# A top-k threshold search that counts above a floor, with one accumulating operation per round in place of two operations

### What does this kernel compute?

```python
k = int(CAPACITY_FACTOR * N / E)          # 256 rows for each of 8 experts
xf = x.reshape(N, D)                      # 2048 x 256
route_prob = softmax(xf @ Ws + bs, axis=-1).T      # 8 x 2048
route_vals, routes = top_k(route_prob, k)
xin = xf[routes]
h = gelu(einsum('ekd,edf->ekf', xin, W1) + b1[:, None, :])
out = einsum('ekf,efd->ekd', h, W2) + b2[:, None, :]
out = out * route_vals[..., None]
final = zeros((N, D)).at[routes.reshape(-1)].add(out.reshape(-1, D))
```

### What does the change do?

The three trial values of a round are no longer built. The floor, all that is known of the threshold so far, is made in one operation on the sums: each sum is compared with 255.5, multiplied by what it is worth in that round, and added up, with the old floor as a fourth element whose count is always large enough. VectorE then compares `key - floor` with constants. ScalarE compares a key that it has moved by the round's constant one round earlier, with the floor as its bias. Behind the search the marks are summed as they are made, so TensorE's offsets no longer wait for the scan; two copies out of PSUM (`offs`, `list_sb`) and one wait are gone. The row index is a sum of two entries, one of which is already multiplied by 128.

```diff
@@ pool_constants
-            for b in range(4):
-                g.tensor_copy(steps_f[:, :, b], trials_f[:, :, 1])
-            g.tensor_scalar(steps_f[:, :, 4], trials_f[:, :, 1], -1.0, None, ALU.mult)
-            order(g.memset(turned[:], 1.0))
-            g.memset(turned[:, 4:5], -1.0)
-            g.tensor_scalar(blk_half[:], blk_ones[:], 0.5, None, ALU.mult).then_inc(consts_ready, 1)
+                g.tensor_scalar(trials_f[:, part, 3], trials_f[:, part, 2], unit / 2, None, ALU.subtract)
+            for b in range(3):
+                g.tensor_copy(floors[:, :, b], trials_f[:, :, 0])
+            g.tensor_scalar(blk_half[:], blk_ones[:], -0.5, None, ALU.mult).then_inc(consts_ready, 1)
@@ dve_part3
+            v.memset(cnt[:, 3:4], float(P))
...
-            tried, searched = trials_f[:, 0], high[:]
+            searched = high[:]
             for r in range(SEARCHES):
-                for b in range(1, 3):
-                    ins = v.tensor_scalar(flags_all[:, b - 1], searched, tried[:, b:b + 1], None, ALU.is_ge, ALU.add,
-                                          accum_out=cnt[:, b - 1:b])
+                for b in range(2):
+                    if r in (0, HIGH_ROUNDS):
+                        ins = v.tensor_scalar(flags_all[:, b], searched, trials_f[:, r, b:b + 1], None, ALU.is_ge, ALU.add,
+                                              accum_out=cnt[:, b:b + 1])
+                    else:
+                        ins = v.scalar_tensor_tensor(out=flags_all[:, b], in0=searched, scalar=floors[:, r, 3:4],
+                                                     in1=trials_f[:, r, b:b + 1].to_broadcast([P, P]), op0=ALU.subtract,
+                                                     op1=ALU.is_ge, accum_out=cnt[:, b:b + 1])
                 ins.then_inc(count_ready, 1)
...
-                if not new and r not in (0, HIGH_ROUNDS):
-                    v.scalar_tensor_tensor(out=base[:], in0=turned[:], scalar=trial[:, 0:1], in1=trials_f[:, r + 1],
-                                           op0=ALU.mult, op1=ALU.add)
-                known = trials_f[:, r + 1] if r in (0, HIGH_ROUNDS) else base[:]
                 dve.wait_ge(count_full, r + 1)
-                order(v.tensor_scalar(flags[:], banks[1][:, 0:3], CAP - 0.5, None, ALU.is_ge, ALU.add,
-                                      accum_out=reached[:]))
-                step = trials_f[:, r, 1:2]
-                if not new:
-                    v.scalar_tensor_tensor(out=trial[:], in0=steps_f[:, r], scalar=reached[:], in1=known,
-                                           op0=ALU.mult, op1=ALU.add).then_inc(tried_ready, 1)
-                    dve.wait_ge(tried_ready, r + 2)
-                    tried = trial
-                else:
-                    order(v.scalar_tensor_tensor(out=thr[:], in0=step, scalar=reached[:], in1=tried[:, 0:1],
-                                                 op0=ALU.mult, op1=ALU.add))
...
+                floor_to = (thr[:, 0:1] if r + 1 == HIGH_ROUNDS else thr[:, 1:2] if r + 1 == SEARCHES else
+                            floors[:, r + 1, 3:4])
+                floor = v.scalar_tensor_tensor(out=flags[:], in0=banks[1][:, 0:4], scalar=CAP - 0.5, in1=floors[:, r],
+                                               op0=ALU.is_ge, op1=ALU.mult, accum_out=floor_to)
+                if r + 1 in (HIGH_ROUNDS, SEARCHES):
+                    order(floor)
...
+                if r + 1 < SEARCHES:
+                    floor.then_inc(tried_ready, 1)
                     dve.wait_ge(tried_ready, r + 2)
...
-            v.tensor_scalar(taken[:, 0], keys[:], t_f, None, ALU.is_gt)
-            order(v.tensor_scalar(taken[:, 1], keys[:], t_f, None, ALU.is_equal))
+            v.tensor_scalar(taken[:, 0], keys[:], t_f, None, ALU.is_gt, ALU.add, accum_out=cnt[:, 0:1])
+            v.tensor_scalar(taken[:, 1], keys[:], t_f, None, ALU.is_equal, ALU.add,
+                            accum_out=cnt[:, 1:2]).then_inc(totals_ready, 1)
+            dve.wait_ge(totals_ready, 1)
             order(v.tensor_tensor_scan(flat3(ranks[:]), flat3(ones_f[:]), flat3(taken[:]), 0.0, ALU.mult, ALU.add))
-            v.tensor_copy(cnt[:, 0:2], ranks[:, :, P - 1]).then_inc(ranks_ready, 1)
             dve.wait_ge(offsets_full, 1)
-            order(v.tensor_copy(offs[:, 0:2], banks[1][:, 8:10]))
             for k in range(2):
-                ins = v.scalar_tensor_tensor(out=ranks[:, k], in0=ranks[:, k], scalar=offs[:, k:k + 1], in1=taken[:, k],
-                                             op0=ALU.add, op1=ALU.mult)
+                ins = v.scalar_tensor_tensor(out=ranks[:, k], in0=ranks[:, k], scalar=banks[1][:, 8 + k:9 + k],
+                                             in1=taken[:, k], op0=ALU.add, op1=ALU.mult)
...
-            order(v.scalar_tensor_tensor(out=posm[:], in0=second[:], scalar=-float(P), in1=posT, op0=ALU.mult, op1=ALU.add))
+            v.scalar_tensor_tensor(out=posm[:], in0=second[:], scalar=-float(P), in1=posT, op0=ALU.mult,
+                                   op1=ALU.add).then_inc(posm_ready, 1)
@@ act_part3
             for r in range(SEARCHES):
                 act.wait_ge(tried_ready, r + 1)
-                    nc.scalar.activation(signs[:], searched[:], ACT.Sign, bias=tried[:, 4:5],
-                                         accum_out=sgn[:]).then_inc(signs_ready, 1)
+                    if r in (0, HIGH_ROUNDS):
+                        ins = nc.scalar.activation(signs[:], searched[:], ACT.Sign, bias=trials_f[:, r, 3:4], scale=-1.0,
+                                                   accum_out=sgn[:])
+                    else:
+                        ins = nc.scalar.activation(signs[:], shifted_key[:], ACT.Sign, bias=floors[:, r, 3:4],
+                                                   accum_out=sgn[:])
+                    ins.then_inc(signs_ready, 1)
+                if r + 1 not in (HIGH_ROUNDS, SEARCHES):
+                    act.wait_ge(signs_ready, r + 1)
+                    nc.scalar.activation(shifted_key[:], searched[:], ACT.Identity, bias=trials_f[:, r + 1, 3:4],
+                                         scale=-1.0).then_inc(shift_ready, 1)
+                    act.wait_ge(shift_ready, r + 1 - (r >= HIGH_ROUNDS))
@@ pe_part3
-                t.matmul(banks[1][:, 0:3], blk_ones[:], cnt[:], start=True, stop=False)
+                t.matmul(banks[1][:, 0:4], blk_ones[:], cnt[:], start=True, stop=False)
...
-            pe.wait_ge(ranks_ready, 1)
+            pe.wait_ge(totals_ready, 1)
@@ dve_part4
             def read_list(x):
-                e, s = x.n, x.slot
+                e = x.n
                 dve.wait_ge(list_full, e + 1)
-                order(v.tensor_copy(list_sb[:, s], v3(banks[5][:, 0:NH * NV], NH)))
-                v.scalar_tensor_tensor(out=idx[:, e], in0=list_sb[:, s, :, 0], scalar=float(P), in1=list_sb[:, s, :, 1],
-                                       op0=ALU.mult, op1=ALU.add).then_inc(idx_ready, 1)
-                v.tensor_reduce(gates[:, e], list_sb[:, s, :, 2:NV], AX.X, ALU.add).then_inc(gates_ready, 1)
+                lists = v3(banks[5][:, 0:NH * NV], NH)
+                with nc.allow_low_precision(reason="a row's number below 2048 is exact"):
+                    v.tensor_reduce(idx[:, e], lists[:, :, 0:2], AX.X, ALU.add).then_inc(idx_ready, 1)
+                v.tensor_reduce(gates[:, e], lists[:, :, 2:NV], AX.X, ALU.add).then_inc(gates_ready, 1)
```

More of the change, by code:

```diff
@@ L152, in build_program @@
         gates, idx = region([("gates", [P, E, NH], F32), ("idx", [P, E, NH], U32)])
-        trials_f, steps_f, turned = region([("trials_f", [P, SEARCHES, 5], F32), ("steps_f", [P, SEARCHES, 5], F32),
-                                            ("turned", [P, 5], F32)])
+        trials_f, floors = region([("trials_f", [P, SEARCHES, 4], F32), ("floors", [P, SEARCHES, 4], F32)])
+        shifted_key = region([("shifted_key", [P, P], F32)])
         blk_half, sgn, signs = region([("blk_half", [P, P], BF16), ("sgn", [P, 1], BF16), ("signs", [P, P], BF16)])
@@ L201, in build_program @@
             [("xgT_hi", [P, 2, MC, CAP], F32R), ("xgT_lo", [P, 2, MC, CAP], F32R), ("hbuf", [P, 2, 2, CAP], F32),
-             ("ybuf", [P, 2, D], F32), ("keys", [P, P], F32), ("thr", [P, 1], F32), ("trial", [P, 5], F32),
-             ("base", [P, 5], F32), ("reached", [P, 1], F32), ("flags", [P, 3], F32),
-             ("cnt", [P, 3], BF16), ("taken", [P, 2, P], F32), ("ranks", [P, 2, P], F32), ("ones_f", [P, 2, P], F32),
+             ("ybuf", [P, 2, D], F32), ("keys", [P, P], F32), ("thr", [P, 2], F32), ("flags", [P, 4], F32),
+             ("cnt", [P, 4], BF16), ("taken", [P, 2, P], F32), ("ranks", [P, 2, P], F32), ("ones_f", [P, 2, P], F32),
              ("offs", [P, 4], F32), ("vals", [P, E, NT, NV], BF16), ("vals_h", [P, E, NT, NH, NV], BF16),
-             ("posm", [P, E, NT], BF16), ("second", [P, E, NT], F32), ("list_sb", [P, 2, NH, NV], F32),
+             ("posm", [P, E, NT], BF16), ("second", [P, E, NT], F32),
```

(57 more changed lines are left out.)

2 lines of the change are left out of this document (removed).

### What did one profiled run look like?

How to read it: one execution, slowest core, us unless ns; L and a number is a source line. 1 busy time by engine, 2 the same in 40 slices (tenths; PEclk the granted TensorE clock), 3 DMA queues, 4 the chain that set the end, 5 groups by cost and what they waited for, 6 DMA issues and landing times.

```text
span 370.1 us, 6439 instructions
## 1 busy us (share of the span) xinstructions
PE 319.9 (86%) x2346; PEld 288.5 (78%) x2346; DVE 287.2 (78%) x659; ACT 184.1 (50%) x357; POOL 195.2 (53%) x247
## 2 busy tenths in 40 slices
PE   8889998899979999999999861116999999999991
PEld 7767886675569999999999851005999999999991
DVE  3898887948888988888888727787588699799850
ACT  2677554555545556775675432362317456652230
POOL 3787889713223468778878766003405515533222
PEclk9999999999999999999999985555999999999998
DMA  7950000000000306306215237001149657612222
GB/s 248 392 192 1 2 0 2 0 0 3 0 2 14 129 29 186 128 16 200 74 70 184 66 121 270 0 1 28 58 127 267 168 193 217 171 16 43 30 30 28
DMA packets 24047, 34.29 MB, mean 93 GB/s; under 512 B 1784, under 2 KB 20560, under 8 KB 23888
## 3 DMA queue, kind: packets, MB, share of 16 engines
q1 hardware_dynamic: 20112, 29.36, 23.7%
q0 software_dynamic: 3072, 4.20, 6.3%
q10 hardware_dynamic: 832, 0.32, 0.4%
HBM read 27.58 MB, written 6.29 MB: 92 GB/s over the span
## 4 chain that ended last, share of the span: by engine, by line
PE 69%; DVE 15%; POOL 7%; ACT 4%; issue 3%; DMA 1%; ACTq 0%; DVEq 0%; POOLq 0%
PE bank L917 12%; PE bank L919 12%; PE bank L918 12%; PE q_banks L917 4%; PE q_banks L918 4%; PE q_banks L919 4%; PE bank L938 4%; DVE flags_all L1271 3%; PE q_banks L718 2%; PE bank L1444 2%; PE bank L736 2%; PE bank L752 2%; PE bank L982 1%; POOL acc L410 1%; DMA X<-in_x 1%
## 5 line engine op out<-in xcount | busy, mean ns | idle before, releaser
L1569 POOL DMA_INDIRECT out_x<-ybuf,idx x16 | 26.3, 1641 | 59.8 <-DVE ybuf L1588 57.7
L1046 POOL TENSOR_TENSOR prob<-prob,rsum 128x1024 f32<-128x1024 f32 x16 | 30.5, 1905 | 18.8 <-DVE rsum L1144 17.3
L917 PE MATMUL bank<-H_hi,PT_hi 128*128 128x256 f32 x128 | 36.3, 284 | 1.7 <-DVE PT_lo L1115 1.7
L917 PE MATMUL bank<-W_hi,h_hi 128*128 128x256 f32 x128 | 37.2, 291 | 0.0
L919 PE MATMUL bank<-H_hi,PT_lo 128*128 128x256 f32 x128 | 36.2, 283 | 0.0
L918 PE MATMUL bank<-H_lo,PT_hi 128*128 128x256 f32 x128 | 36.2, 283 | 0.0
L919 PE MATMUL bank<-W_hi,h_lo 128*128 128x256 f32 x128 | 36.2, 283 | 0.0
L918 PE MATMUL bank<-W_lo,h_hi 128*128 128x256 f32 x128 | 36.2, 283 | 0.0
L1549 POOL DMA_INDIRECT xg<-xn_rows,idx x16 | 18.5, 1158 | 29.5 <-DVE idx L1615 25.3
L1026 ACT ACTIVATE prob<-prob 128x1024 f32<-128x1024 f32 x16 | 16.9, 1059 | 33.5 <-DVE prob L1165 33.4
L1526 ACT ACTIVATE hbuf<-bank,b_cols 128x256 f32<-128x256 f32 x32 | 13.4, 472 | 40.1 <-PE bank L919 40.1
(11 more groups left out here) (269 smaller groups left out, 1063.6 us busy)
## 6 DMA issues: line engine op xcount, KB each, us to landing
W_raw<-in_L_ffn_W SPq DMA_DIRECT2D x16, 1024.0 KB, 5.7
X<-in_x SPq DMA_DIRECT2D x4, 512.0 KB, 6.2
xn_rows<-xn SPq DMA_DIRECT2D x16, 128.0 KB, 1.7
out_x<-X SPq DMA_DIRECT2D x4, 512.0 KB, 3.5
Wq<-in_L_xattn_Wq SPq DMA_DIRECT2D x1, 1024.0 KB, 10.9
Wk<-in_L_xattn_Wk SPq DMA_DIRECT2D x1, 1024.0 KB, 13.8
Wv<-in_L_xattn_Wv SPq DMA_DIRECT2D x1, 1024.0 KB, 15.0
Wo<-in_L_xattn_Wo SPq DMA_DIRECT2D x1, 1024.0 KB, 16.9
```

What stands on the lines that cost most here:

```text
L917: t.matmul(out_ps, hi, rhs_hi, start=first, stop=False)
L1046: g.tensor_tensor(prob[:, s], prob[:, s], rsum[:, s].unsqueeze(2).to_broadcast([P, HX, CK]), ALU.mult).then_inc(prob_ready, 1)
L1569: g.indirect_dma_start(out_flat, bass.IndirectOffsetOnAxis(ap=idx[:, e, h:h + 1], axis=0), ybuf[:, h], None, bounds_check=last_row, oob_is ...
```

### What were the times without the change?

| | |
|---|---|
| time of the kernel, median of 3 runs | 373.63 us |
| span of the profiled execution | 370.1 us |
| TensorE busy in the span | 319.9 us (86%) |
| VectorE busy in the span | 287.2 us (78%) |
| 224 to 249 us (search): VectorE, ScalarE, TensorE busy | 20.68, 9.78, 3.69 us |
| the same stretch: mean granted TensorE clock | 0.50 |
| 249 to 260 us (list of rows, first gather): VectorE, TensorE busy | 8.58, 6.78 us |
| the same stretch: mean granted TensorE clock | 0.50 |
| one ordinary round of the search (count at 234.63 us to count at 236.03 us) | 1.40 us |
| ScalarE's sign operation with the read of its sum, start to end (236.03 to 236.52 us) | 0.49 us |
| part of TensorE in the chain that ended last, whole kernel | 69% |
| part of VectorE in that chain | 15% |
| `UNREAD` matmuls before the first expert, start to end | 3.33 us |

### Faster or slower?

New time over old: 0.9895, so faster.

The changed kernel takes 369.86 us (median of 4 runs, 368.73 to 370.48) against 373.75 us (median of 4 runs, 373.61 to 375.89) for the kernel before: a ratio of 0.9895, with a 95% interval of 0.9852 to 0.9937. That is 3.9 us less, with an interval of some 2.4 to 5.5 us.

What follows compares the result with a forecast made beforehand. From 224 to about 260 us the kernel was taken as a chain of short dependent operations, TensorE waiting for VectorE. Savings of 3.9 + 0.5 + 0.2 + 0.0 = 4.6 us gave 369.0 us, range 368.2 to 370.5.

Steps and rivals of the forecast that it cites:

- The new trial values: In each of the 15 search rounds, building them cost 0.27 us; dropping them was booked as 15 x 0.26 = 3.9 us.
- The two-input counts: In each search round, the second count starts about 0.26 us after the first, the old pace; nothing booked.
- The feared 0.07 us per count: More likely smaller loss: a two-input count that also sums costs 0.07 us more, 26 times, 1.8 us; 370.8 us, no separate chance.
- ScalarE's second pass: In each search round, sign 0.49 us, shift about 0.40 and two short waits, some 0.95 us, inside about 1.14 us.
- The rival in which this pass sets the round: ScalarE's identity and sign with waits take over 1.5 us instead of 0.95, giving about 375.5 us; no separate chance.
- the marks and the offsets: Behind the search, summed marks cost about 0.15 us more, scan to offset addition 0.67 us less: net 0.52 us saved.
- the list's copy: Behind the search, the copy of the list before the first index was booked as 0.20 us saved.
- the wait: Behind the search, dropping the wait after `posm` was booked as 0.03 us saved.
- Gather and unread matmuls shift together: Ahead of the experts, both hang on the list read before the first index, so they move together.
- a saving arrives whole: The experts' matmuls start earlier and fill TensorE to the end, so the 4.6 us saved should arrive in full.
- the old operation on VectorE that ran while TensorE added up the counts: In the old search rounds, the `base` operation ran in TensorE's shadow, so dropping it gives nothing.

Runs made afterwards that it cites:

- a second and longer comparison: The changed kernel once more, unaltered, in five rounds against the kernel before: 369.99 us (11 runs) against 372.82 us (27 runs), ratio 0.991.

### Why was the prediction right, and where it was off?

The forecast was 369.0 us, 4.6 us less, with a range of 368.2 to 370.5, faster with near certainty; measured were 369.86 against 373.75 us, 3.9 us less, and in a second and longer comparison 369.99 against 372.82 us, 2.8 us less. The main cause is the one named: a search of 15 dependent rounds, in which VectorE and TensorE wait for each other, lost one dependent operation per round. A round went from 1.40 to 1.15 us, and the 15 rounds took 3.90 us less in the first pair of profiles, 3.6 us in a pair without slowed rounds. With the rounds' change alone the kernel took 369.40 us, a ratio of 0.9913 (0.9883 to 0.9943).

- **The new trial values cost 0.26 us a round, 15 times, 3.9 us.** The mechanism is right, and the size nearly: 3.90 us between the probabilities and the first mark (23.14 and 19.24 us), but two of the old rounds ran 0.06 and 0.10 us longer in that profile, beside GpSimd's conversion of the probabilities. With no such rounds in either profile, it is 3.6 us (22.88 and 19.25 us), so that the exact 3.9 was luck. The accumulating operation was as long as the one whose place it took, 0.16 us with 0.08 for the read of its sum.
- **The two-input counts keep the pace of the old ones.** Right: the second count starts 0.28 us behind the first, where the old ones needed 0.27. The feared 0.07 us per count did not come. (Its price, 370.8 us, lay outside the stated range.) What did come was not booked: beside the same work of GpSimd, these counts grew from 0.35 to 0.56 and 0.62 us in four of ten profiles, 0.5 us in all.
- **ScalarE's second pass fits, 0.95 us in a round of 1.14.** Right, and measured: with the pass made twice ScalarE set the round at 1.25 us, and the added pass was worth 0.30 us, so a single one gives 0.95 us. The rival in which this pass sets the round did not come; its 375.5 us also does not follow from its 1.5 us a round, which by the prediction's own sum gives some 374.4 us (0.1 us more in 15 rounds, 0.7 us less behind the search).
- **Behind the search 0.52 us for the marks and the offsets, 0.20 for the list's copy, 0.03 for the wait.** Right in the sum, a little low: 0.83 us from the first mark to the first index, with 0.52 and 0.20 us as booked, while the next operation starts 0.11 us sooner without the wait, not 0.03. That part alone left the kernel at 373.05 us, a ratio of 1.0007 (0.9974 to 1.0040): 0.8 us is seen in the trace and not in the median.
- **Gather and unread matmuls shift together, and a saving arrives whole, as the experts fill TensorE to the end.** This is the step that failed. The stretch from the probabilities to expert 0's first product became 4.87 us shorter, yet the kernel only 3.9 us by medians, and 3.2 us between the two profiled executions. What the experts take depends on whether TensorE's clock is back when they begin: 108.8 us from their first product to the end if it is, 110.2 to 111.1 us if it comes back 3.4 to 5.3 us behind that product, until when products start 0.21 to 0.22 us apart and not 0.12. Both happened to one and the same program: its clock was back at 255.9 us in one execution, 2.2 us ahead of expert 0, and at 260.8 us in another, 4.3 us behind. A late clock thus takes 1.4 to 2.3 us of the gain. In the first profile of the changed kernel, though, the clock was in time. There the missing part was lost ahead of the changed code, 1.65 us: 1.16 us by a fall of the clock at 105.7 us and 0.49 us at the very start. That fall was seen in two of ten profiles without added matmuls there, once with the new rounds and once with the old ones.
- **The base of the sum.** 373.63 us was the median of three runs that agree within 0.3 us, but the profile came from an execution of some 371.9 us (span 370.1 plus 1.8). With 27 runs the kernel before had 13 at 371.7 to 372.1 us, and others at 373 to 374 and 376 us. The price list was read from one execution and the base from others, two us away. From the median of the 27 runs, 372.82 us, the same 4.6 us would have given 368.2 us, 1.8 us below what the changed kernel took beside them. So that the measured time fell near the forecast is in part luck.

What stays open: whether the shorter search makes a late clock more frequent. The two profiles with both the old rounds and the old work behind them had it back in time (108.80 and 108.85 us to the end), while of eleven with the new rounds nine had it late; but one with the old rounds and the new work behind them was late as well (110.3 us). The times point the same way without proving it: the kernel before ran at its lowest level, where its profiles with the clock in time lie, in 13 of 27 runs (371.66 to 372.12 us), the changed kernel near its shortest (366.84 us) in one of 11. Medians on one chip say 2.8 us (372.82 and 369.99), the shortest runs say 4.8 us (371.66 and 366.84), which is also what the profiles say of the stretch itself.

### What carries over to other kernels?

In a loop of small operations that wait for each other across engines, count the dependent operations per round and not the busy time: an operation whose accumulator already gives the next input removes a whole step, 0.25 us here, while one that another engine's work covers is free, as was the old operation on VectorE that ran while TensorE added up the counts. Give a second engine its independent share one round ahead, and measure its slack by doing that work twice. When a saving ends at the start of dense TensorE work after an idle stretch, ask if TensorE's clock will be back by then, and judge changes of under 2 us by stretches of the trace between fixed events, since medians of a few runs mix in where the clock changed.

### What did the runs show of the hardware?

- TensorE's clock changed in the same code at different times: back at 255.9 us or at 260.8 us, so that the same work behind it took 108.8 or 110.6 us. The unaltered changed kernel ran from 366.84 to 371.73 us, its mean granted clock from 0.951 to 0.934.
- What TensorE did before the clock rose: in the second profile of the changed kernel it was busy for 5.56 of the 5.90 us from 250.00 to 255.90, with products of 10 columns, unread matmuls and transposes, and the clock came back only at 260.8 us. With isolated unread matmuls in each idle time it came back at 260.8 us too. With fourteen unread matmuls in a row, begun at 254.8 us, it came back at 260.5 us, before expert 0 began at 262.2 us; these three are single profiles.
- The clock fell at 105.7 us behind idle times of TensorE of 0.57 and 1.27 us, the latter the longest in that stretch (0.73 us busy from 104 to 106 us). In the profile of the kernel before it stayed up behind idle times of 0.59 and 1.27 us at the same place. It fell at 21.4 and 21.5 us in two other profiles, both times behind 1.38 us of idle time, and stayed up behind 1.39 us in the profile of before.
- An added ScalarE pass over 128 elements per partition cost 0.30 us in a row of passes, though each shows as 0.40 us busy (242.33, then 242.63 us).
- The first gather instruction on GpSimd took 2.10 us instead of 1.34 in all three profiles in which the first list was read ahead of VectorE's one-hot operation, so that both ran at once. The overlap alone is not the rule: in one of these profiles a later gather that began during such an operation (258.31 us) took 1.00 us, as the gathers without one do.
